# Sparse expert layers on sorted slots: layers 1 to 3 compute only each row's two chosen experts

## The diff under test

Layer 0 stays dense over the eight groups. Layers 1 to 3 run as six passes, each one layer over one half of the rows (16 tiles). A pass has 19 slots of 256 rows, a fixed number that is enough for any split of the 4096 chosen row-expert pairs among the four experts. During one pass the other half of the rows is prepared for the next: GpSimd gathers each row's two results from DRAM by indirect transfers, VectorE adds them to the state, computes norm, logits, ranks and row numbers, and GpSimd scatters each normalised row twice to its expert's region in DRAM. A table in SBUF tells SyncE, slot by slot, which rows and which expert to load. The scaled and split first weights are packed in DRAM during layer 0; every slot loads its expert's two weight blocks anew, double-buffered. The attention of a batch is spread over six slots.

```diff
+    HT = NT // 2
+    CAP = HT * P
+    W = 2 * P
+    NS = (2 * CAP + E * (W - 1)) // W
+    NP = 2 * (L - 1)
+    RING = 8
+    W1C = 2 * F + FC
+    W2C = FC * D + D
...
+            def load_wb1(s):
+                p = s // NS
+                if s % NS == 0:
+                    sp.wait_ge(dve_tab, p + 1)
+                if s >= 2:
+                    sp.wait_ge(act_gelu, 2 * s - 2)
+                e = entry(s, 1, E - 1)
+                sp.dma_start(wb1[s % 2][:].bitcast(fp32),
+                             pk1_d[p // 2 * E:p // 2 * E + E][bass.ds(e, 1)].rearrange("o p f -> p (o f)")).then_inc(ld_wb1[s % 2], 16)
...
+            def load_xs(s):
+                p = s // NS
+                if s % NS == 0:
+                    sp.wait_ge(scat[p % 2], 16 * 2 * HT * (p // 2 + 1))
...
+            def gather(r, t):
+                use = ((r - 2) * HT + t) // RING
+                if use > 0:
+                    pool.wait_ge(dve_new, (((r - 2) * HT + t - RING) // 2) + 1)
+                for k in range(2):
+                    G.indirect_dma_start(
+                        out=gy[:, t % RING, k], out_offset=None, in_=ys_d[r % 2][:, :],
+                        in_offset=bass.IndirectOffsetOnAxis(ap=idx[r % 2][:, k, t:t + 1], axis=0)
+                    ).then_inc(gath[t % RING], 16)
+            def scatter(r, t):
+                pool.wait_ge(dve_xh, r * HT + t + 1)
+                for k in range(2):
+                    G.indirect_dma_start(
+                        out=xs_d[r % 2][:, :],
+                        out_offset=bass.IndirectOffsetOnAxis(ap=idx[r % 2][:, k, t:t + 1], axis=0),
+                        in_=xh[:, t], in_offset=None).then_inc(scat[r % 2], 16)
...
+            def r_combine(r, j):
+                h = r % 2
                 for k in range(2):
+                    if k > 0:
+                        own.wait()
+                    for t in (2 * j, 2 * j + 1):
+                        s_t = state[:, tile_of(r, t)]
+                        if k == 0:
+                            dve.wait_ge(gath[t % RING], 32 * (((r - 2) * HT + t) // RING + 1))
+                        ins = V.scalar_tensor_tensor(s_t, gy[:, t % RING, k], cw[h][:, k, t:t + 1], s_t,
+                                                     ALU.mult, ALU.add)
...
+            def slot_hidden(s):
+                pe.wait_ge(ld_wb1[s % 2], 16 * (s // 2 + 1))
+                pe.wait_ge(dve_lo, s + 1)
+                for i in range(2):
+                    if 2 * s + i >= 3:
+                        pe.wait_ge(act_gelu, 2 * s + i - 2)
+                    for f in (2 * i, 2 * i + 1):
+                        o = bank[(2 * s + i) % NH_PS][:, (f % 2) * W:(f % 2 + 1) * W]
+                        hi, lo = (wb1[s % 2][:, c + f * P:c + (f + 1) * P] for c in (0, F))
+                        T.matmul(o, hi, xT_hi[s % 2][:, 0:W], start=True, stop=False)
+                        T.matmul(o, lo, xT_hi[s % 2][:, 0:W], start=False, stop=False)
+                        ins = T.matmul(o, hi, xT_lo[s % 2][:, 0:W], start=False, stop=True)
+                    ins.then_inc(pe_hid, 1)
...
+            for p in range(NP):
+                g0 = p * NS
+                if p > 0:
+                    pe.wait_ge(dve_lo, g0)
+                to_tx(g0, 0)
+                to_tx(g0 + 1, 1).then_inc(pe_tx, 2)
+                slot_hidden(g0)
+                for k in range(NS):
+                    g = g0 + k
+                    b = batch_at(g, 0, 2)
+                    if b is not None:
+                        spread_results(b)
+                    if k + 1 < NS:
+                        slot_hidden(g + 1)
+                    if k + 2 < NS:
+                        pe.wait_ge(dve_lo, g + 2)
+                        ins = to_tx(g + 2, 0)
+                        if p + 1 < NP and 0 <= k - 2 < NPAIR:
+                            ins = rows_to_tx(p + 1, k - 2)
+                        ins.then_inc(pe_tx, 1)
+                    attend(g)
+                    slot_outputs(g)
```

More of the change, by code:

```diff
@@ L119, in attention_and_experts_kernel @@
         heads = sb("heads", [P, NH, TOP])
-        half = sb("half", [P, GT])
-        grp = [sb(f"grp{i}", [P, GT, D]) for i in range(2)]
+        half = sb("half", [P, HT])
+        tri = sb("tri", [P, P])
+        earlier = sb("earlier", [P, 8, 8])
+        ebase = sb("ebase", [P, E])
+        steps8 = sb("steps8", [1, 8])
+        upto = sb("upto", [1, E - 1, E])
+        slots = sb("slots", [1, NS])
+        slot_rows = sb("slot_rows", [1, NS])
         xhat = sb("xhat", [P, GT, D])
@@ L315, in wait, with batch_at, group_of, ranked @@
                     self.eng.wait_ge(self.s, n)
[L317 to L337, removed]
+        def batch_at(g, i, lag):
+            b = g // CYC - lag
+            return b if g % CYC == i and 0 <= b < B else None
+        def group_of(pair_end):
+            for q, (a, z) in enumerate(GROUPS):
+                if z == pair_end:
+                    return q
+            return None
+        def ranked(r, q):
+            return r * NQ + q + 1
+        def renewed(r, j):
+            return (r - 2) * NPAIR + j + 1
+        def stored(s, i):
+            return (s - i + 2) // 3
+        def tile_of(r, t):
+            return (r % 2) * HT + t
         block = ctx.enter_context(nc.Block())
@@ L377, in _ @@
+            for j in range(0, NPAIR, 2):
+                store_out(NP + 1, j)
+            sp.wait_ge(st_out, 16 * NPAIR)
         @block.scalar
@@ L435, in exponentials @@
                 bring_gelu()
[L437 to L469, removed]
-                weigh(n2)
@@ new lines, in _ @@
+            own(G.memset(half[:], 0.5))
+            own(G.memset(ident[:], 0.0))
+            own(G.memset(ones[:], 1.0))
+            own(G.memset(eye[:], 1.0))
+            own(G.memset(before4[:], 0.0))
+            own(G.memset(before[:], 0.0))
+            own(G.memset(heads[:], 1.0))
+            own(G.memset(rw[:, L * E:], 0.0))
+            own(G.memset(rb[:, L * E:], 0.0))
+            own(G.memset(in_mid[:], 1.0))
+            own(G.iota(slot[:], pattern=[[1, SEL]], base=0, channel_multiplier=0,
+                       allow_small_or_imprecise_dtypes=True))
@@ new lines, in _ @@
+            deviation(0)
+            own(G.memset(tri[:], 0.0))
+            own(G.memset(earlier[:], 0.0))
+            own(G.memset(upto[:], 0.0))
+            count(ebase[:], CAP, E)
+            count(steps8[:], W, 8)
+            count(slots[:], 1, NS)
+            count(slot_rows[:], W, NS)
+            for h in range(2):
+                own(G.memset(tab[h][:], 1))
+            own.wait()
+            select(tri[:], ALU.is_ge, 1.0, 0, [[-1, P]], 1)
+            select(earlier[:], ALU.is_ge, 1.0, 0, [[-1, 8], [1, 8]], 0)
@@ new lines, in scatter_group, with gather_all @@
+            def scatter_group(r, q):
+                pool.wait_ge(dve_idx, ranked(r, q))
+                for t in range(2 * GROUPS[q][0], 2 * GROUPS[q][1]):
+                    scatter(r, t)
+            def gather_all(r):
+                for i in range(3):
+                    pool.wait_ge(st_y[i], 16 * stored((r - 1) * NS, i))
+                for t in range(HT):
+                    gather(r, t)
+                    if t == 3 and r - 2 + EXD < NG:
+                        exact_root(norm2, 2 * (r - 2 + EXD) + 2)
+                    if r < NP and t == HT - 4:
+                        r_deviation(r, 0)
@@ new lines, in _ @@
+            for n in range(NG):
+                if n + 2 < NG:
+                    first_sd(n + 2)
+                if n + 1 < NG:
+                    deviation(n + 1)
+                if n in (3, 5):
+                    r_deviation(0, (n - 3) // 2)
+                if n % 2 == 0:
+                    exact_root(var, n + 1)
+                else:
+                    exact_root(norm2, n + 1)
+                if n == 4:
+                    pool.wait_ge(ld_zero, 64)
+                    scatter_group(0, 0)
+                if n == 6:
+                    scatter_group(0, 1)
@@ new lines, in _ @@
+            for p in range(NP):
+                r = p + 1
+                if r >= 2:
+                    gather_all(r)
+                else:
+                    r_deviation(r, 0)
+                if r < NP:
+                    r_deviation(r, 1)
+                    scatter_group(r, 0)
+                    pool.wait_ge(dve_idx, ranked(r, 1))
+                    for t in range(2 * GROUPS[1][0], HT):
+                        scatter(r, t)
+                        if t == HT - 4 and p + EXD < NG:
+                            exact_root(var, 2 * (p + EXD) + 1)
@@ new lines, in r_normalise @@
+            def r_normalise(r, first, n):
+                for q in range(NQ):
+                    if first == tiles(q).start:
+                        dve.wait_ge(pool_rsd, ranked(r, q))
+                        own(V.reciprocal(r_rsd[:, tiles(q)], r_sd[:, tiles(q)]))
+                        own.wait()
+                if first == 0 and r > 0:
```

(125 more changed lines are left out.)

1380 lines of the change are left out of this document (799 added, 581 removed).

## The program it belongs to

```python
def _moe_layer(x, rw, rb, g, b, w1, b1, w2, b2):
    logits = jnp.einsum('bsh,he->bse', x, rw) + rb
    probs = jax.nn.softmax(logits, axis=-1)
    vals, idx = jax.lax.top_k(probs, 2)
    vals = vals / vals.sum(axis=-1, keepdims=True)
    xhat = layernorm(x)                              # over the 128 features
    xe = xhat[None] * g[:, None, None, :] + b[:, None, None, :]
    h = jax.nn.gelu(jnp.einsum('ebsh,ehf->ebsf', xe, w1) + b1[:, None, None, :], approximate=False)
    y = jnp.einsum('ebsf,efh->ebsh', h, w2) + b2[:, None, None, :]
    expert_out = x[None] + y
    comb = jnp.einsum('bsk,bske->bse', vals, jax.nn.one_hot(idx, E, dtype=x.dtype))
    return jnp.einsum('bse,ebsh->bsh', comb, expert_out)

for l in range(4):
    x = _moe_layer(x, ...)
```

## The kernel as it stood

| | before |
|---|---|
| median of two runs | 1073.42 us (1072.81 to 1074.03) |
| profiled execution's span | 1071.7 us |
| TensorE (PE) busy | 1047.7 us, 98% |
| VectorE (DVE) busy | 734.3 us, 69% |
| ScalarE (ACT) busy | 481.4 us, 45% |
| GpSimd (POOL) busy | 139.8 us, 13% |
| HBM read, written | 10.84 MB, 2.10 MB |
| chain that ended last | PE 93%, DVE 5%, DMA 1% |

### One profiled run, no edit

One profiled execution on the slowest core, in us unless ns is written; L12 is line 12 of the kernel. 1 busy time (PEld: TensorE's weight loads), 2 busy tenths in 40 slices (PEclk: granted clock), 3 DMA queues, 4 the chain that ended last, 5 costly groups with the idle time before them and its releaser, 6 DMA issues.

```text
span 1071.7 us, 19976 instructions
## 1 busy us (share of the span) xinstructions
PE 1047.7 (98%) x7093; PEld 914.8 (85%) x7093; DVE 734.3 (69%) x2878; ACT 481.4 (45%) x886; POOL 139.8 (13%) x225
## 2 busy tenths in 40 slices
PE   4999999999899999999999999999999999999998
PEld 2989898589889888998888888888888888888887
DVE  7878787479777777889656655665766556655665
ACT  3445455243244444333555354535453545354534
POOL 4111111111111110112001100110111001100110
PEclk8999999999999999999999999999999999999999
DMA  9400000000000000000000000000000000000000
GB/s 277 129 1 0 0 0 0 1 1 2 1 1 0 0 0 0 1 2 1 1 2 0 0 0 0 0 1 1 1 1 11 11 0 10 10 10 0 10 12 10
DMA packets 14197, 13.58 MB, mean 13 GB/s; under 512 B 1200, under 2 KB 10052, under 8 KB 14148
## 3 DMA queue, kind: packets, MB, share of 16 engines
q1 hardware_dynamic: 12908, 11.86, 3.8%
q10 hardware_dynamic: 1240, 1.08, 0.4%
HBM read 10.84 MB, written 2.10 MB: 12 GB/s over the span
## 4 chain that ended last, share of the span: by engine, by line
PE 93%; DVE 5%; DMA 1%; issue 0%; SPq 0%; ACT 0%; DVEq 0%; ACTq 0%
PE bank L1181 42%; PE bank L1170 11%; PE bank L1172 11%; PE bank L1171 11%; PE bank L1219 3%; PE bank L1156 2%; PE bank L1255 1%; PE bank L1148 1%; PE bank L1142 1%; PE bank L1128 1%; PE bank L1229 1%; PE bank L1235 1%; PE bank L1237 1%; PE bank L1141 1%; PE bank L1248 1%; DMA raw<-in_L_ffn_w 1%
## 5 line engine op out<-in xcount | busy, mean ns | idle before, releaser
L1181 PE MATMUL bank<-w,hid 128*128 128x128 f32 x4096 | 482.2, 277 | 0.0
L1181 PEld LDWEIGHTS bank<-w,hid 128*128 128x128 f32 x4096 | 471.5, 192 | 11.3 <-issue 5.5
L454 ACT ACTIVATE hid<-bank,bias_l 128x512 f32<-128x512 f32 x512 | 341.4, 688 | 244.0 <-PE bank L1172 240.8
L854 DVE SCALAR_TENSOR_TENSOR grp<-bank,comb,grp 128x128 f32<-128x128 f32 x512 | 144.2, 344 | 192.9 <-PE bank L1181 190.8
L1170 PE MATMUL bank<-xT_hi,w_hi 128*128 128x512 f32 x512 | 217.0, 424 | 2.8 <-ACT hid L454 2.8
L1172 PE MATMUL bank<-xT_hi,w_lo 128*128 128x512 f32 x512 | 203.8, 398 | 0.0
L1171 PE MATMUL bank<-xT_lo,w_hi 128*128 128x512 f32 x512 | 203.4, 397 | 0.0
L1170 PEld LDWEIGHTS bank<-xT_hi,w_hi 128*128 128x128 f32 x512 | 97.1, 190 | 31.0 <-ACT hid L454 10.5
L1172 PEld LDWEIGHTS bank<-xT_hi,w_lo 128*128 128x128 f32 x512 | 97.1, 190 | 23.5
L1171 PEld LDWEIGHTS bank<-xT_lo,w_hi 128*128 128x128 f32 x512 | 97.7, 191 | 17.1
L407 ACT ACTIVATE th<-arg 128x16 f32<-128x16 f32 x33 | 7.1, 217 | 197.1 <-DVE arg L824 197.1
(11 more groups left out here) (197 smaller groups left out, 1182.1 us busy)
## 6 DMA issues: line engine op xcount, KB each, us to landing
raw<-in_L_ffn_w SPq DMA_DIRECT2D x4, 1024.0 KB, 8.4
x_in<-in_L_attn_x SPq DMA_DIRECT2D x8, 256.0 KB, 8.9
out<-x_in SPq DMA_DIRECT2D x7, 256.0 KB, 2.3
out<-x_in SPq DMA_DIRECT2D x4, 64.0 KB, 1.6
proj<-in_L_attn_in_proj_w SPq DMA_DIRECT2D x1, 192.0 KB, 4.8
proj<-in_L_attn_out_w SPq DMA_DIRECT2D x1, 64.0 KB, 5.1
dev<-in_L_ffn_b SPq DMA_DIRECT2D x3, 8.0 KB
raw<-in_L_ffn_w SPq DMA_DIRECT2D x3, 0.5 KB, 13.4
```

Of the source, the lines that this page charges most:

```text
L454: nc.scalar.activation(hid[e % 2][:, f, :], h_ps[e][f][:], ACT.Gelu, bias=bias_l[:, e * FC + f:e * FC + f + 1],).then_inc(act_h[f], 1)
L854: ins = V.scalar_tensor_tensor(grp[s][:, t], y_ps[e % 2][:, t * D:(t + 1) * D], comb[s][:, t, e:e + 1], grp[s][:, t], ALU.mult, ALU.add)
L1181: ins = T.matmul(y_ps[e % 2][:, t * D:(t + 1) * D], hid[e % 2][:, f, t * P:(t + 1) * P], w2[:, e, f], start=(f == 0), stop=(f == FC - 1))
```

## Timing with the edit

Slower: a run takes 1.6% more time than it did.

The kernel takes 1090.78 us (median of two runs, 1088.60 to 1092.97) against 1073.42 us before: a ratio of 1.0163, 95% interval 1.0138 to 1.0187. It became 1.6% slower where 10% faster was forecast. The profiled execution of after spans 1086.9 us.

What follows compares the result with a forecast made beforehand. TensorE was taken to bound every layer: 850 us alone, plus 60 for boundaries, 45 for the tail and some 10 for contention gave 965 us, 8 times in 10 between 885 and 1070.

Steps and rivals of the forecast that it cites:

- 850 us of TensorE alone: Whole kernel: TensorE's end near 850 us, about 255 us taken off, transposes, ranks and logits giving back some 35 us.
- 60 us for six pass boundaries: Between passes: last scatter, load, transposes and splits before the first matmul, then a gather; 10 us on each of six.
- 45 us of tail: End of the kernel: 32 gathers run with TensorE idle, put at 45 us.
- 10 us of contention: Whole kernel: some 10 us added to TensorE's time, boundaries and tail for engines contending.
- strongest way to slower: Passes: 64 unpriced GpSimd indirect transfers; at 2 us each, a pass 140 us, total about 1170 us; slower overall 0.11.
- layer 0 as it was: Layer 0, with attention: taken over unchanged from the kernel before in TensorE's sum, no added time.
- full granted clock for the passes: TensorE's matmuls: priced from rows measured at full granted clock, with no term for a lower one.
- some 90 us of VectorE work a pass against 84 us of TensorE: Each pass: VectorE's pieces, like a 0.344 us 128x128 update, come to about TensorE's time.
- 1.34 MB a slot at 281 GB/s: Each slot: weights, rows and indirect transfers take 4.5 us of DMA, about a slot's 4.4 us with attention.

## Looking back

### Why the prediction was wrong

**What it had right.** The forecast was 965 us: 850 us of TensorE alone, 60 us for six pass boundaries, 45 us of tail, 10 us of contention. TensorE is busy 858.6 us, some 15 us of it matmuls at the lower clock, which the sum did not have. The tail behind the last matmul is 48.9 us: 32 gathers, 1.25 us from one to the next. That its 45 us came so near is in part luck, since the forecast had no price for a gather but that of another kind of operation, 1.03 us. A boundary costs 7.7 to 8.9 us from the last product of a pass to the first of the next, where 10 us had been put. GpSimd's indirect transfers, named as the strongest way to slower, take 0.96 us each and some 1.26 us from one to the next, 64 in about 81 us of a pass of some 126 us, and were not it: without the gathers the tail shrank to 13 us and the passes stayed at 728 us.

**The step that failed: "some 10 us for contention".** The forecast took TensorE to be the limit inside a pass, with one small term for everything else. In the six passes TensorE is busy 597 us of 728 and idle 131 us. The five boundaries, which had a term of their own, are 34 us of that; the other 97 us, within the passes, stand against the 10. A slot comes every 6.4 us (727 us for 114 slots), and TensorE is busy for 5.2 of them: 3.44 us is a slot alone, measured where nothing else runs, and attention and routing come on top. The main cause of the slower time is the idle time in the passes, 122 us more than before in the same layers. It swallows well over half of the 204 us that were saved, and with the tail's 49 us and the late start of the slots, 48 us, more than all.

**What the idle time is made of.** Not bytes: with weight transfers cut to 128 columns the DMA share halved and the time stayed at 1090.4 us. SyncE's one queue is a part of it, but at the edges: each of a slot's four transfers reads its address or expert from the table, the transfers start some 1.15 us apart, and with constant addresses the spacing fell to some 0.45 us and the time by 21 us, nearly all of it at the boundaries and in the last pass. With the six passes run as one stream besides, the time fell by another 29 us, 6 us a boundary.

The ordinary slots, those in the middle of the first five passes, with attention and routing beside the expert's matmuls, felt none of this. They came every 6.14 us, with 68 us of idle time in 85 slots, and with loads, drains, gathers and the packing of weights all taken out, at 978 us, they still came every 6.15 us, 65 us idle. Their idle time comes from the chain of small steps through ScalarE and VectorE. In that kernel TensorE idles 78 us in the slots: 41 us before a slot's first product, always until VectorE has split the slot's rows into a high and a low part, and 31 us in attention, waiting for VectorE. Where the first product came late, ScalarE's cast, delayed by attention's exponentials, was the last cause for 23 us, and VectorE's own order for 18 us. Replacing the exponentials and their table loads by a short copy took off 26.5 us more, and the waits on ScalarE's cast went. A step of the kernel before has 28 us of matmuls to put a batch's attention under; a slot has 3.4 us, and ScalarE's 4.7 us of exponentials no longer fit beneath it; nor does a run of routing's operations on VectorE of 2.6 us in front of the split that the next slot needs. That ScalarE's part costs time is shown by the run without exponentials. VectorE's part is read from the trace, 24 us before first products and 34 us in attention once the exponentials are gone; what taking it out would give back stays open: putting the split of the rows ahead of attention and routing made the time 1180 us, since attention then waited in its turn.

**The second step that failed: "layer 0 as it was".** The forecast took layer 0 over unchanged. The first expert matmul behind it starts at 310.8 us where it started at 262.4. TensorE idles 35 us between 60 and 310 us, where it idled under 1 us from 60 to 262, and its own busy time there is 13.5 us longer, at a granted clock of 0.93. VectorE's new work in layer 0 (packing the first weights, and the first half's routing) makes TensorE wait, and then the first rows and weights must come back from DRAM: 12.7 us of waiting at once. With no wait for table or scatter, but all the packing, the first slot started at 309.9 us, no sooner; with ten of the twelve packings left out as well, 17 us sooner. The other 31 us were not taken apart.

**The clock.** The sum took the full granted clock for the passes. It is 0.94 on average there. At the start of a pass, after some 6 us of idling, it is 0.50, the level of 1.2 GHz, and a slot's twelve first matmuls have 2.5 us from first to last start where they have 1.4 us at 2.4 GHz. Over the 114 slots 16 show it, and these matmuls take some 15 us longer in all. That is nearly as much as the kernel lost, but it goes with the idle time: without loads, drains, gathers and exponentials only 6 slots show it, and 5 us.

**The range.** It ended at 1070 us because only one way to slower had been priced, a slow GpSimd. The way that came true, several engines that each work in order and wait for one another slot by slot, was not priced at all. Its rows were there: VectorE was busy 152 of 250 us under attention before, and some 90 us of VectorE work a pass against 84 us of TensorE was in the forecast's own text, without a term for two engines that wait for one another. Measured, VectorE is busy 75 us a pass and TensorE 100 us. One figure of that text is off as well: 1.34 MB a slot at 281 GB/s are 4.8 us, not 4.5. Nothing hung on it: half the bytes left the time where it was.

### What to carry to other kernels

When work is cut on the engine that is full, list what had been running under that work, for each piece (an exponential, a chain of small vector operations, a DMA's landing), and hold its length against the new, shorter unit: what was longer than the unit now shows. Here TensorE, 88% busy in an ordinary stretch of slots, and VectorE, 74% busy beside it, waited for each other in program order and neither was full; a sum by the fuller engine needs a term of its own for that, not a rounding. Taking out a wait is worth something only where it ends last: the loads, the gathers and the drains each left the ordinary slots as slow as they were. A table that steers DMAs costs a register read for each transfer on the queue that issues it; the bytes may be free and the issue not.

### What was not expected of the hardware

- Transfers whose addresses are read from SBUF into a register start some 1.15 us apart on SyncE, against some 0.45 us with constant addresses; the trace's slice for it shows only 0.35 to 0.41 us.
- 1.1 MB a slot of loads and stores, with the indirect transfers at a DMA share of 0.67, cost no time by their bytes: half the share gave the same 1090 us; only with the register reads gone as well were the bytes worth 9 us.
- An indirect transfer of 128 rows of 512 bytes holds GpSimd for 0.96 us, gather and scatter alike (0.96 and 0.99). With nothing else running the gathers start 1.25 us apart, so four of them make 5 us for a pair of tiles; the landing, 2.5 us after the issue, is hidden behind the next ones.
